# All ten copies of the queries between quadrants on ScalarE, eight of them behind the copies of the transposed probabilities

## The diff under test

ScalarE makes all ten copies. The two of 64 partitions (slot 2) come right behind the exponentials, where its four copies were; the eight of 32 partitions (slots 1 and 3) come behind the three copies of the transposed probabilities. VectorE makes none, so `finish` follows `q_add` directly. Ahead of step 0 ScalarE makes all ten in a row. The scores wait for one semaphore.

```diff
-            def q_spread(p):
+            def q_spread_two(p):
                 act.wait_ge(q_copied, p + 1)
-                for i in range(QUADS):
-                    f = (i + 1) % QUADS
-                    copy(qT[QUAD * i:QUAD * (i + 1), 1, :, :, :],
-                         qT[QUAD * f:QUAD * (f + 1), 0, :, :, :]).then_inc(q_spread_act, 1)
+                for i in (0, 2):
+                    f = (i + 2) % QUADS
+                    copy(qT[QUAD * i:QUAD * (i + 2), 2, :, :, :],
+                         qT[QUAD * f:QUAD * (f + 2), 0, :, :, :]).then_inc(q_spread_act, 1)
+
+            def q_spread_odd(p):
+                for s in (1, 3):
+                    for i in range(QUADS):
+                        f = (i + s) % QUADS
+                        copy(qT[QUAD * i:QUAD * (i + 1), s, :, :, :],
+                             qT[QUAD * f:QUAD * (f + 1), 0, :, :, :]).then_inc(q_spread_act, 1)
...
-            q_spread(0)
+            q_spread_two(0)
+            q_spread_odd(0)
...
                 exps(p)
                 if not is_last(p):
-                    q_spread(p + 1)
+                    q_spread_two(p + 1)
                 for g in range(GROUPS):
                     probs_copy(p, g)
+                if not is_last(p):
+                    q_spread_odd(p + 1)
...
-            def q_spread(p):
-                dve.wait_ge(q_copied, p + 1)
-                for i in (0, 2):
-                    f = (i + 2) % QUADS
-                    nc.vector.tensor_copy(qT[QUAD * i:QUAD * (i + 2), 2, :, :, :],
-                                          qT[QUAD * f:QUAD * (f + 2), 0, :, :, :]).then_inc(q_spread_dve, 1)
-                for i in range(QUADS):
-                    f = (i + 3) % QUADS
-                    nc.vector.tensor_copy(qT[QUAD * i:QUAD * (i + 1), 3, :, :, :],
-                                          qT[QUAD * f:QUAD * (f + 1), 0, :, :, :]).then_inc(q_spread_dve, 1)
...
             q_add(0)
-            q_spread(0)
             x_normalise(1)
...
                     q_add(p + 1)
-                    q_spread(p + 1)
                 if not first:
                     finish(p - 1)
...
-                pe.wait_ge(q_spread_act, p * QUADS + QUADS)
-                pe.wait_ge(q_spread_dve, p * 6 + 6)
+                pe.wait_ge(q_spread_act, p * 10 + 10)
```

More of the change, by code:

```diff
@@ L163, in xattn_ffn_kernel @@
         q_spread_act = sem("q_spread_act")
-        q_spread_dve = sem("q_spread_dve")
         gmax_ready = sem("gmax_ready")
```

## What the kernel has to compute

```python
def reference(x, ctx, Wq, bq, Wk, bk, sign, scale):    # x 32x56x512, ctx 32x1500x512, float32
    # cross-attention of the normalised x on ctx; the values are ctx itself
    Q = einsum('btx,dx->btd', layernorm(x), Wq) + bq
    K = einsum('bpx,dx->bpd', ctx, Wk) + bk
    attn = softmax(einsum('btd,bpd->btp', Q, K) / sqrt(512))
    x = x + einsum('btp,bpd->btd', attn, ctx)
    # feed-forward with a matrix of signs
    return x + einsum('bsi,io->bso', layernorm(x), sign) * softplus(scale)
```

## Where the time went without the edit

| what | value |
|---|---|
| timed runs, median (range) | 560.33 us (560.27 to 561.71) |
| profiled execution: time, span | 564.06 us, 562.3 us |
| TensorE matmuls busy | 526.7 us, 94% of the span |
| VectorE, ScalarE busy | 399.8 us (71%), 120.2 us (21%) |
| chain that ended last | TensorE 83%, VectorE 10%, ScalarE 2% |
| a middle step in that chain: attended, then scores | 10.44 us from 292.42, 10.87 us from 302.87 |
| ScalarE's last copy of probabilities in that step | 0.56 us from 292.49 |
| granted clock, scores of step 0 (47 to 51 us) | 0.50 |
| granted clock, attended of step 0 (69 to 72 us) | 0.50 |

### Profiler output for the unedited kernel

How to read it: one execution, slowest core, us unless ns; L and a number is a source line. 1 busy time by engine, 2 the same in 40 slices (tenths; PEclk the granted TensorE clock), 3 DMA queues, 4 the chain that set the end, 5 groups by cost and what they waited for, 6 DMA issues and landing times.

```text
span 562.3 us, 14419 instructions
## 1 busy us (share of the span) xinstructions
PE 526.7 (94%) x6014; PEld 296.9 (53%) x6014; DVE 399.8 (71%) x658; ACT 120.2 (21%) x248; POOL 25.6 (5%) x75
## 2 busy tenths in 40 slices
PE   7966799999999999999999999999999999999996
PEld 7444436455464646455464646455464646365444
DVE  1249767878777777878777777888777777887622
ACT  0130502204050402204050402204050402213030
POOL 1000000000000000000000000000000000000000
PEclk7896999999999999999999999999999999999999
DMA  8906465481918366381918365381918366480000
GB/s 289 409 23 272 195 255 229 152 349 35 424 56 339 141 248 248 145 352 39 425 49 346 134 254 242 150 347 49 422 42 354 126 266 233 168 313 17 19 17 16
DMA packets 21683, 115.15 MB, mean 205 GB/s; under 512 B 3231, under 2 KB 3231, under 8 KB 9119
## 3 DMA queue, kind: packets, MB, share of 16 engines
q1 hardware_dynamic: 21660, 114.81, 52.3%
HBM read 111.13 MB, written 3.67 MB: 204 GB/s over the span
## 4 chain that ended last, share of the span: by engine, by line
PE 83%; DVE 10%; issue 3%; ACT 2%; DMA 1%; SPq 0%; POOLq 0%; POOL 0%; ACTq 0%
PE scores L637 32%; PE attended L621 30%; PE bank_c L598 11%; DVE qT L418 3%; PE scores L678 2%; DVE result L469 2%; DVE qT L405 2%; PE bank_a L611 2%; ACT xnT L308 2%; PE bank_a L583 2%; PE attended L666 1%; PE bank_b L611 1%; DVE qT L414 1%; PE bank_c L670 1%; DMA bkc<-in_L_xattn_bk 1%
## 5 line engine op out<-in xcount | busy, mean ns | idle before, releaser
L372 DVE STREAM_TRANSPOSE turned<-keys 128x768 f32<-128x768 f32 x256 | 235.5, 954 | 57.1 <-PE scores L637 53.6
L637 PE MATMUL scores<-turned,qT 32*56 32x384 f32 (+1 forms) x4096 | 178.3, 485 | 7.8 <-DVE turned L372 7.8
L621 PE MATMUL attended<-keys,probsT 125*56 125x512 f32 x768 | 169.8, 598 | 1.4 <-ACT probsT L308 1.4
L637 PEld LDWEIGHTS scores<-turned,qT 32*56 32x56 f32 x4096 | 94.3, 126 | 93.7 <-issue 44.5
L621 PEld LDWEIGHTS attended<-keys,probsT 125*56 125x56 f32 x768 | 51.5, 131 | 107.4 <-issue 104.2
L308 ACT ACTIVATE xnT<-bank_a 128x480 f32<-128x480 f32 x16 | 9.1, 571 | 322.3 <-PE bank_a L583 322.3
L598 PE MATMUL bank_c<-xnT,wqk 128*128 128x112 f32 x512 | 61.2, 278 | 4.9 <-ACT xnT L308 4.9
L598 PEld LDWEIGHTS bank_c<-xnT,wqk 128*128 128x128 f32 x512 | 58.4, 192 | 8.4 <-ACT xnT L308 7.5
L308 ACT ACTIVATE qT<-qT 32x448 f32<-32x448 f32 x64 | 36.8, 575 | 21.2 <-DVE qT L405 20.0
L423 DVE TENSOR_REDUCE gmax<-scores 120x4 f32<-120x1536 f32 x16 | 28.1, 1758 | 17.7 <-PE scores L637 17.7
L324 ACT ACTIVATE probs<-scores,ebias 120x512 f32<-120x512 f32 x48 | 32.4, 684 | 13.2 <-DVE ebias L430 13.2
(11 more groups left out here) (79 smaller groups left out, 328.0 us busy)
## 6 DMA issues: line engine op xcount, KB each, us to landing
keys<-in_ctx SPq DMA_DIRECT2D x95, 1024.0 KB, 8.0
x_norm<-in_x SPq DMA_DIRECT2D x32, 112.0 KB
x_res<-in_x SPq DMA_DIRECT2D x32, 112.0 KB
out<-result SPq DMA_DIRECT2D x32, 112.0 KB
keys<-in_L_xattn_Wk SPq DMA_DIRECT2D x1, 1024.0 KB, 4.9
keys<-in_L_xattn_Wq SPq DMA_DIRECT2D x1, 1024.0 KB, 8.3
keys<-in_L_ffn_sign SPq DMA_DIRECT2D x1, 1024.0 KB, 22.8
keys<-in_ctx SPq DMA_DIRECT2D x1, 896.0 KB
```

Of the source, the lines that this page charges most:

```text
L372: nc.vector.transpose(turned[:, j % SLOTS, :, :, :].rearrange("p b k c -> p (b k) c"), keys[par][:, :, :, QUAD * j:QUAD * (j + 1)].rearran ...
L621: mm = pe.matmul(attended[b * HALF:b * HALF + T, :], probsT[0:Q, k, b * HALF:b * HALF + T], keys[par][0:Q, b, k, :], start=(k == 0), stop= ...
L637: mm = pe.matmul(columns[b * HALF:b * HALF + T, :, 0:n], qT[rows, (j - i) % QUADS, j // QUADS, b, :], turned[rows, j % SLOTS, b, :, 0:n], ...
```

## Forecast, written ahead of the run

The prediction took TensorE to bound the kernel and summed savings of 5.3 (middle steps), 2.0 (start), 1.2 (attended of step 0) and 0.8 us (its clock spell) to 9.3 us, so 551.0 us, range 548.5 to 554.5.

## Timing with the edit

The kernel now needs 1.5% less time.

The changed kernel takes 552.43 us (median; 551.61 to 553.17) beside 561.02 us for the kernel before in the same comparison: ratio 0.9845, 95% interval 0.9821 to 0.9869, so 8.6 us less (7.3 to 10.0 by the interval).

A forecast was written before the change was run, and what follows sets the result against it.

The forecast's parts named there:

- The main cause: Steps 1 to 14: off VectorE's copies, the result starts 0.38 us earlier, and TensorE's work with it; 5.3 us in all.
- What is moved costs nothing where it stands: Middle steps: ScalarE's eight copies at 0.59 us take 4.8 us from about 293, before the next scores at 302.87.
- The feared collision with VectorE's transposes: Strongest way to slower: eight copies stretch to 1.6 us each, hold 15 scores back 2.7 us each, about 591 us; slower 0.02.
- The place of the eight: Middle steps: the eight copies run from about 293 and end at 297.5, while the next scores start at 302.87.
- The start: Ahead of step 0: VectorE reaches the turns 2.5 us earlier; scores start 1.1 us and end 2.0 us earlier.
- Step 0: Attended of step 0 starts 1.2 us earlier, with two ScalarE copies ahead instead of four.
- slow spell of the clock: Attended of step 0, 12.12 us against 10.44 at 0.5 clock: may vanish with a shorter wait, counted as 0.8 of 1.7 us.

## Looking back

### Why the prediction was right

It said 551.0 us, within 548.5 to 554.5, and 9.3 us saved; the kernel takes 552.43 us and saved 8.6 (7.3 to 10.0).

- **The main cause, right in place and size.** The prediction said that the result of the feed-forward, which TensorE's transposes of the probabilities into `bank_a` wait for, stood 0.38 us behind the copies of the queries in VectorE's order, in each of 14 steps: 5.3 us. A middle step went from 31.56 to 31.17 us, and TensorE's wait for the result from 12.9 to 7.5 us in all. Moving VectorE's copies behind the result, with nothing taken off VectorE, gave 5.7 us by itself (ratio 0.9899, 0.9876 to 0.9922). This is the main cause of the gain. So the gain of the middle steps is one of order on VectorE, not of ScalarE doing VectorE's work: with its 2.4 us of copies kept, VectorE still had 0.67 us to spare ahead of the ninth of a step's transposes of the context (the turns), which waits for the scores to free a slot.
- **What is moved costs nothing where it stands, right.** Eight copies at 0.59 us were to take 4.8 us beside attended; they took 4.76 us and ended 5 us ahead of the next scores. The Trainium skill (VectorE: DVE Perf Modes, section on the TRN2 errata) gives a ScalarE operation between places in SBUF 224 cycles at 1.2 GHz and its elements along the free dimension over a perf-mode factor; with no such factor that is an estimate of 560 ns for 448 elements. The trace agrees closely, with 575 ns. A copy of 64 partitions costs the same as one of 32 (1.18 us for two, 4.76 us for eight). The feared collision with VectorE's transposes did not come: 954 ns each before and after.
- **The place of the eight is what makes them free, right, and dearer than thought.** The prediction let the eight start only behind the copies of the probabilities. Put ahead of them, they made the kernel 620.51 us (one execution): TensorE waits 2.6 us in steps 1 to 14 for the first probabilities, and its clock falls during that wait in ten of the fourteen.
- **The start, right in place, its size in part the clock's.** The scores of step 0 were to start 1.1 us earlier and to end 2.0 us earlier; they started 0.8 us and ended 2.2 us earlier, and the start alone gave 1.9 us (ratio 0.9966, 0.9949 to 0.9983). The full 2.6 us of the earlier turns were not to be had: the scores now wait for ScalarE's ten copies, until 45.37 us, and then run at the 0.50 clock until about 49 us, so that they ended 0.95 us after the last turn before and 1.4 us after it now. How much is lost there is not fixed: in the kernel with the eight copies ahead of the probabilities, whose start is the same, the 0.50 clock lasted until 50 us and the scores ended 2.15 us after the last turn.
- **Step 0, right in place, in size a matter of chance.** Attended was to start 1.2 us earlier, by two copies fewer ahead of the probabilities, and did: its wait fell from 1.36 to 0.17 us. The prediction counted half of a 1.7 us slow spell of the clock as saved (1.6 us by the rows, 12.12 against 10.51). With ScalarE's four copies moved behind the probabilities and nothing else, 2.5 us were saved (ratio 0.9956, 0.9940 to 0.9973), which leaves about 1.1 us beside the wait of 1.36 us; that this is the spell is the likely reading, but only one execution was traced. The prediction tied the spell to the length of the wait. That is not the whole of it: with VectorE's copies moved behind the result the same wait of 1.36 us stood there, and attended took 10.51 us. The profile after has no spell, and that is part of the reason why the two profiles differ by 11.1 us where the timed runs differ by 8.6.

The three parts alone multiply to 0.9899 x 0.9956 x 0.9966 = 0.982, at the lower edge of what the whole measured (0.9845, 0.9821 to 0.9869). Added up they come to 10.1 us beside 8.6: they account for the whole gain, and the 1.5 us between is within their intervals.

### What to carry to other kernels

When an engine with idle time still sets the end, look at what stands ahead of the one instruction that the bound engine waits for: here 2.4 us of copies, which the bound engine needed only some twelve microseconds later, stood in front of it and held it back by 0.4 us in each of 14 steps, and changing the order on the same engine gave two thirds of the gain. Before work is moved to another engine, look at that engine's order too: the same eight copies were free behind the copies of the probabilities and cost 68 us ahead of them, a third of it through the clock that fell during the waits.

### What the runs showed of the hardware that was not expected

The granted clock after a short wait of TensorE is not the same each time. A wait of 1.36 us ahead of attended in step 0 ended in the 0.50 clock in the profile of the kernel before (12.12 us for attended) and in the one with the start changed alone (11.91 us), but not in the one with VectorE's copies behind the result (10.51 us). Within one execution, with the eight copies ahead, a wait of 2.57 us was followed by full clock in one step (10.51 us) and ended in half clock in the next (13.28 us); from step 3 to step 13 three lengths come round in turn, 13.2 to 13.3, 12.0 to 12.1 and 10.51 us. From execution to execution it differs too: of the twelve timed ones with the start changed alone, the three shortest (557.6 to 558.5 us) had a mean granted clock of 0.987 and the seven longest (560.8 to 561.8 us) of 0.980 to 0.982. The Trainium skill (TensorE: Matmul & The Clock Gate, Part 1) says that the clock gate's window runs free of the kernel, so that the same kernel meets it at different phases; the runs agree with that. In these traces a wait cost its own length and, in some steps, 1.4 to 2.8 us more of attended.
